# DLRM tower: a ninth table on chip for the last two blocks, and five tiles of table 21 gathered by SyncE

## The chip, the cores and the metric

The kernel runs on one core of a Trainium2 chip. The metric is the device time of one execution in microseconds (us); less is better. The kernel is written engine by engine: TensorE (PE) multiplies, VectorE (DVE) and ScalarE (ACT) work elementwise, GpSimd (POOL) issues indirect DMAs, SyncE (SP) issues plain DMAs. Each engine runs its own list of instructions in order, and waits on semaphores are written by hand.

## What is computed

For each of 2048 samples, 26 embedding rows of 128 numbers are looked up by the sample's ids (tables of 125000, 12500, 1250 or 1000 rows), the sample's dense row is added as the 27th feature, all pairs of features are multiplied, and a small network follows:

```python
e = jnp.stack([tbl_0[ids[:, 0]], tbl_1[ids[:, 1]], ..., tbl_25[ids[:, 25]]], axis=1)
combined = jnp.concatenate([e, r_dense_x[:, None, :]], axis=1)
interact = jnp.einsum('bfd,bgd->bfg', combined, combined)
z = interact[:, _TRIU_I, _TRIU_J]                    # 351 pairs of the 27 features
h = jnp.concatenate([z, r_dense_x], axis=1)          # 479
h = jnp.maximum(h @ W_top1 + b_top1, 0.0)            # 512
h = jnp.maximum(h @ W_top2 + b_top2, 0.0)            # 256
y = h @ W_top3
```

## The kernel before, in words

**Tiles and blocks.** The samples lie in 16 tiles of 128, two tiles to a block, so there are eight blocks s = 0 to 7 with tiles (s,0) and (s,1).

**Two ways to a feature.** Eight features, all of tables with 1000 rows, are looked up on TensorE: their tables lie on chip, each as a high and a low part of 8 chunks of 125 rows (`table_hi`, `table_lo`). VectorE builds a one-hot of the ids against each chunk (`build`, L858, eight compares at L879), and TensorE multiplies chunk by one-hot (`lookup_part`, L428, L445): 8 matmuls with the high part and 8 with the low for one feature and block. A lookup is cut in four parts of 4 matmuls. Two one-hot buffers exist, so the one-hot k waits for the lookup k-2. The other 18 features are gathered: GpSimd issues one indirect DMA for each feature and tile (L395), which writes 128 rows into `rows[:, t]`; those of (s,t) start when the tile (s-1,t) is drained.

**Table 21 by number.** For the tiles (3,1), (5,1) and (7,1), table 21 isn't gathered by GpSimd. SyncE loads 16 row numbers at a time into registers (L356) and issues one plain DMA a row (L360) into `rows_by_row`, which has two places. One load and its 16 rows are called a batch here; a tile takes eight.

**Filling.** TensorE transposes the gathered rows into three PSUM banks, group by group (`rows_fill`, L455, matmuls at L472; six groups of up to four features), ScalarE drains each bank into `features`. Group 4 is [21, 23, 25], group 5 is [4], group 2 is [20, 22, 24, dense].

**A block on TensorE** (`superblock`, L595): fills of (s,0), among them the dense half of layer 1 (L518) and the transposes of z of the block before (`z_fill`, L478); the second half of L518, which waits for `zT_lo`; layer 1 (L524); the grams of (s,0) (L501) with four lookups of block s+1 between them (`gram_beside_lookups`, L587: two parts behind each gram group); fills of (s,1) with layer 2 (L535) between them; z of (s,0); the grams of (s,1) with the other four lookups. z goes PSUM, ScalarE (`high_z`), VectorE (`low_z`, L927), back to TensorE as `zT_hi` and `zT_lo`.

**SyncE's order** (L364 to L371) is a loop over steps (s,t), s = 1 to 7:

```python
wait_drained(sp, s - 1, ROWT[t][-1])
load_dense(t, s * 2 + t)
if s < SUPER - 1:
    spread_ids(s + 1, t)
    load_rows(BY_ROW_BLOCKS[(s - 1) // 2], 2 * ((s - 1) % 2) + t)
```

So a step (s,t) is issued while the block s-1 runs. `spread_ids(u, half)` (L333) copies the ids of four on-chip features of block u to all partitions; it overwrites those of the block before and waits until that block's four one-hots are built (`onehot_built`). `load_rows` issues two batches.

**The start.** SyncE loads the ids once for the gathers (`gather_ids`), and then again in six strided pieces in the order in which tiles lie in `features` (`ids_raw`, L310); the table loads follow. VectorE casts the second copy, TensorE transposes it, ScalarE stores it for the spreads. The tables are split in high and low parts as they land.

## Time and profile before

| | |
|---|---|
| time, median of 3 runs | 396.85 us (396.52 to 397.24) |
| the profiled execution's own time | 396.85 us |
| its span | 395.1 us (395.06) |
| PE busy | 361.6 us, 92% |
| POOL busy | 281.6 us, 71% |
| ACT busy | 247.1 us, 63% |
| DVE busy | 208.8 us, 53% |
| DMA | 30.45 MB, 77 GB/s mean |

The span runs from the first to the last instruction of the program; the execution's own time is 1.8 us longer. A matmul's end in the trace is modelled and overlaps the next one's start, so the time of a row of matmuls is read from the start of one group to the start of the next. SPq rows are DMA issues of SyncE, which count as busy time of no engine. The granted TensorE clock is 1.00 in all stretches.

### The profile page before, as it was taken

The numbers are of one execution on the slowest core, as the hardware profiler recorded it, in microseconds if no ns is written. First come the engines' busy times: TensorE is split into PE (matmuls) and PEld (weight loads), VectorE is DVE, ScalarE is ACT, GpSimd is POOL, SyncE is SP. The second block draws the span as 40 slices with busy tenths as digits, with TensorE's granted clock in tenths as the row PEclk, the third lists the DMA queues.
The fourth block names the chain that finished last, engine by engine and source line by source line (L and its number), as shares of the span: only waits on it lengthen the run. The fifth ranks groups of instructions, "written<-read, shape, count | busy, mean of one in ns | idle before, by whom it ended". The sixth has DMA issues, their size and how long they took to land. (4 is left out here: it accounts for less than half of the span.)

```text
span 395.1 us, 9211 instructions
## 1 busy us (share of the span) xinstructions
PE 361.6 (92%) x2910; PEld 345.1 (87%) x2910; DVE 208.8 (53%) x791; ACT 247.1 (63%) x712; POOL 281.6 (71%) x292
## 2 busy tenths in 40 slices
PE   0788798999999999979999999989999999989887
PEld 0667798989998999979998999979999999979785
DVE  5896766444565447453474447463564447540344
ACT  2564666755766576656768467556767557667552
POOL 5877777777777777777777777777777777777400
PEclk9999999999999999999999999999999999999999
DMA  6985522212222221322222221312323222111100
GB/s 158 248 216 146 152 79 56 81 57 72 70 61 78 61 81 49 87 56 62 80 60 79 63 81 53 85 54 62 80 59 79 59 58 60 49 54 56 40 2 1
DMA packets 19849, 30.45 MB, mean 77 GB/s; under 512 B 8612, under 2 KB 12012, under 8 KB 19801
## 3 DMA queue, kind: packets, MB, share of 16 engines
q0 software_dynamic: 9120, 18.70, 17.9%
q1 hardware_dynamic: 10681, 11.17, 10.5%
q8 instruction: 23, 0.38, 0.4%
q14 instruction: 25, 0.20, 0.2%
HBM read 29.80 MB, written 0.05 MB: 76 GB/s over the span
## 5 line engine op out<-in xcount | busy, mean ns | idle before, releaser
L395 POOL DMA_INDIRECT rows<-in_tbl,gather_ids x285 | 280.8, 985 | 89.2 <-issue 86.6
L703 ACT ACTIVATE gram_sb<-gramp 27x104 f32<-27x104 f32 x488 | 121.6, 249 | 72.1 <-PE gramp L501 67.0
L879 DVE TENSOR_SCALAR onehot<-ids_all 125x256 fp32r<-125x256 f16 x512 | 128.0, 311 | 61.0 <-PE lookp L445 57.7
L501 PE MATMUL gramp<-features 128*123 128x104 f32 x992 | 122.7, 269 | 2.5 <-ACT features L703 2.3
L501 PEld LDWEIGHTS gramp<-features 128*123 128x123 f32 x992 | 116.3, 187 | 4.4 <-issue 4.2
L445 PE MATMUL lookp<-onehot,table_hi 125*128 125x256 f32 x512 | 79.3, 297 | 6.1 <-DVE onehot L879 6.0
L445 PE MATMUL lookp<-onehot,table_lo 125*128 125x256 f32 x512 | 75.7, 291 | 0.0
L445 PEld LDWEIGHTS lookp<-onehot,table_hi 125*128 125x128 f32 x512 | 66.8, 193 | 8.4 <-DVE onehot L879 8.4
L445 PEld LDWEIGHTS lookp<-onehot,table_lo 125*128 125x128 f32 x512 | 66.2, 193 | 0.0
L703 ACT ACTIVATE features<-fillp 128x512 f32<-128x512 f32 (+1 forms) x64 | 48.7, 761 | 2.9 <-PE fillp L472 2.1
L890 DVE STREAM_TRANSPOSE gram_sb<-gram_sb 128x832 f32<-128x832 f32 (+2 forms) x18 | 17.1, 948 | 48.5 <-issue 44.6
L472 PE MATMUL fillp<-ident,rows 128*128 128x128 f32 x192 | 31.9, 275 | 6.6 <-DMA rows<-in_tbl,gather_ids 4.2
L703 ACT ACTIVATE features<-lookp 128x512 f32<-128x512 f32 x32 | 26.1, 863 | 16.1 <-PE lookp L445 15.7
L472 PEld LDWEIGHTS fillp<-ident,rows 128*128 128x128 f32 x192 | 23.4, 141 | 11.0 <-ACT scratch L703 4.5
L703 ACT ACTIVATE features<-gramp 128x512 f32<-128x512 f32 (+3 forms) x36 | 25.2, 700 | 8.8 <-PE gramp L472 4.7
L535 PE MATMUL mlpp<-w_sb,h 128*128 128x256 f32 x112 | 28.9, 380 | 0.0
L769 ACT ACTIVATE h<-mlpp,b_sb 128x256 f32<-128x256 f32 x28 | 11.8, 471 | 26.7 <-PE mlpp L524 26.7
L524 PE MATMUL mlpp<-zT_hi,w1z_hi 126*128 126x256 f32 x84 | 24.8, 295 | 0.0
L524 PE MATMUL mlpp<-zT_hi,w1z_lo 126*128 126x256 f32 x84 | 23.5, 279 | 0.0
L524 PE MATMUL mlpp<-zT_lo,w1z_hi 126*128 126x256 f32 x84 | 23.4, 279 | 0.0
L535 PEld LDWEIGHTS mlpp<-w_sb,h 128*128 128x128 f32 x112 | 19.1, 191 | 1.4
L472 PE MATMUL gramp<-ident,rows 128*128 128x128 f32 x109 | 17.3, 275 | 2.7 <-DMA rows<-in_tbl,gather_ids 2.7
(81 smaller groups left out, 234.6 us busy)
## 6 DMA issues: line engine op xcount, KB each, us to landing
rows_by_row<-in_tbl SPq DMA_DIRECT2D x384, 0.5 KB
rows<-in_tbl,gather_ids POOLq DMA_INDIRECT x285, 2.5
ids_all<-ids_dram SPq DMA_DIRECT2D x14, 250.0 KB
features<-in_tbl SPq DMA_DIRECT2D x4, 448.0 KB
rows<-in_r_dense_x SPq DMA_DIRECT2D x16, 64.0 KB
rows<-in_tbl SPq DMA_DIRECT2D x2, 448.0 KB
w_sb<-in_W_top SPq DMA_DIRECT2D x1, 512.0 KB
scratch<-in_tbl SPq DMA_DIRECT2D x1, 448.0 KB
```

The source lines that it names most:

```text
L395: pool.indirect_dma_start(rows[:, t, SLOTS.index(f), :], None, tables[f], bass.IndirectOffsetOnAxis(ap=gather_ids[:, s * 2 + t, f:f + 1], ...
L445: last = pe.matmul(lookp[g % 2][:, j * SB:(j + 1) * SB], table[:, k, c, :], onehot[:, k % HOTS, c, :], start=(half == 0 and c == 0), stop= ...
L472: last = pe.transpose(fillp[bank][:, j * D:(j + 1) * D], src, ident[:, :])
L501: last = pe.matmul(bank[0:GW, q * 4 * GC:(q + 1) * 4 * GC], quad.rearrange("d j f -> d (j f)")[:, 0:GW], quad[:, :, 0:GC], start=True, sto ...
L524: last = pe.matmul(units(n), w[:, c, n * P:(n + 1) * P], zT[:, c, :], start=False, stop=(c == ZC - 1 and w is w1z_lo), skip_group_check=True)
L535: last = pe.matmul(mlpp[:, 0, t * N2:(t + 1) * N2], h1[:, c, t * P:(t + 1) * P], w2_sb[:, c, :], start=(c == 0), stop=(c == N1 // P - 1))
L703: return act.activation(o, i, ACT.Copy)
L769: last = act.activation(h1[:, n, :], mlpp[:, half, n % 2 * SB:(n % 2 + 1) * SB], ACT.Relu, bias=b1_sb[:, n:n + 1])
L879: last = dve.tensor_scalar(onehot[:, k % HOTS, c, :], ids_all[0:RP, g, j, :], float(c), None, ALU.is_equal)
L890: return dve.transpose(gramsT[:, :, :].rearrange("p g f -> p (g f)")[:, flat], grams[:, :, :].rearrange("p g q -> p (g q)")[:, flat])
```

## The change

The change has six parts.

- Feature 20 (a table of 1000 rows) becomes a ninth on-chip table. Its lookup is used in blocks 6 and 7 only (`LATE_FROM`); in blocks 0 to 5 it is gathered as before. The ninth table is loaded behind W_top1's rows, into the place that the third one was staged in, and is split within block 0.
- In blocks 6 and 7 a second tile's grams (those of blocks 5 and 6, where the lookups of the next block stand) have five lookups between them instead of four, three parts behind each gram group.
- Table 21 is fetched by number for five tiles, (2,0), (3,0), (4,1), (5,1) and (7,0), instead of three. Each step of SyncE issues three batches in a fixed sequence of 40. The numbers are stored times 512, as byte addresses, so that no address is computed for each row.
- The second id load goes. Ids for lookups are cast from `gather_ids`, in the plain order of tiles; where tiles lie in reverse order in `features` (blocks 1, 4 and 7) the spread is two DMAs that swap the halves.
- Table loads are then the second thing that SyncE issues. ScalarE makes a first small copy right away, and each table's high part stands ahead of the drain of its ids.
- `h2` has no buffer of its own any more; it lies in the place of the turned grams. w3 and b2 share the buffer that stages part of W_top1, and are loaded in step (1,1).

```diff
-    ONEHOT = [f for group in LOOKUPS for f in group]
+    LATE, LATE_FROM = 20, SUPER - 2
+    ONEHOT = [f for group in LOOKUPS for f in group] + [LATE]
...
-    ROW_BATCH = 16
-    BY_ROW, BY_ROW_BLOCKS = 21, [3, 5, 7]
+    ROW_BATCH, ROW_BYTES = 16, 4 * D
+    BY_ROW, BY_ROW_TILES = 21, [(2, 0), (3, 0), (4, 1), (5, 1), (7, 0)]
+    BATCHES = 3
...
+    def filled_of(g, s):
+        return [f for f in GROUPS[g] if not (f == LATE and s >= LATE_FROM)]
+
     def gathers_of(s, t, part):
-        return [f for g in PARTS[part] for f in GROUPS[g] if f != NF and not by_row(s, t, f)]
+        return [f for g in PARTS[part] for f in filled_of(g, s) if f != NF and not by_row(s, t, f)]
...
+    def hots_of(s):
+        return NO + (s >= LATE_FROM)
+
+    def hot(s, k):
+        return sum(hots_of(u) for u in range(s)) + k
+
+    def groups_of(s):
+        return NL + (s >= LATE_FROM)
+
+    def pair(s, g):
+        return sum(groups_of(u) for u in range(s)) + g
...
-        h2 = sb("h2", [P, 2, N2], fp32)
+        h2 = gram_sb[:, 1].rearrange("p f q -> p (f q)")[:, 0:2 * N2].rearrange("p (t n) -> p t n", t=2)
+        head = sb("head", [P, 2, N2], fp32)
+        w3_rows, b2_rows = head[:, 0], head[:, 1]
...
+        table_raw.append(table_raw[ROWS_PLACES])
...
-            for at, tiles in ID_RUNS:
-                sp.dma_start(ids_raw[:, at, :], ids_v[:, tiles, :]).then_inc(ids_loaded, 16)
...
+            sp.wait_ge(lo_ready, ROWS_PLACES + 1)
+            load_table(NO)
             sp.wait_ge(ids_stored, 16)
 
             def spread_ids(u, half):
 
-                sp.wait_ge(onehot_built, (u - 1) * NO + (half + 1) * HALF)
-                row = ids_dram[u * NT + half * HALF:u * NT + (half + 1) * HALF, :]
-                sp.dma_start(ids_half_of(half), bass.AP(row.tensor, row.offset, [[0, RP], [SB, HALF], [1, SB]])).then_inc(ids_spread[half], 16)
+                sp.wait_ge(onehot_built, hot(u - 1, HALF) if half == 0 else hot(u, 0))
+                row = ids_dram[u * NI + half * HALF:u * NI + (half + 1) * HALF + half, :]
+                if first_tile(u % RING) == 0:
+                    sp.dma_start(ids_half_of(half), bass.AP(row.tensor, row.offset, [[0, RP], [SB, HALF + half], [1, SB]])).then_inc(ids_spread[half], 16)
+                else:
+                    for t in range(2):
+                        sp.dma_start(ids_half_of(half)[:, :, (1 - t) * P:(2 - t) * P],
+                                     bass.AP(row.tensor, row.offset + t * P, [[0, RP], [SB, HALF + half], [1, P]])).then_inc(ids_spread[half], 16)
...
-            def load_rows(s, quarter):
-
-                n = BY_ROW_BLOCKS.index(s)
+            def load_rows(batch):
+
+                n, c = batch // (P // ROW_BATCH), batch % (P // ROW_BATCH) * ROW_BATCH
+                s, t = BY_ROW_TILES[n]
                 if n >= 2:
-                    wait_drained(sp, BY_ROW_BLOCKS[n - 2], ROWT[1][ROW_GROUP])
-                k = s * NT + NO
-                place = 1 if first_tile(s % RING) == 0 else 0
-                for c in range(quarter * P // 4, (quarter + 1) * P // 4, ROW_BATCH):
-                    _, numbers = nc.values_load_multi_w_load_instructions(
-                        row_ids[k:k + 1, place, c:c + ROW_BATCH], engines=[mybir.EngineType.SP],
-                        min_val=0, max_val=tables[BY_ROW].shape[0] - 1, skip_runtime_bounds_check_because="row numbers lie within their table")
-                    for j, number in enumerate(numbers):
-                        sp.dma_start(rows_by_row[c + j:c + j + 1, n % 2, :],
-                                     tables[BY_ROW][bass.ds(number, 1), :]).then_inc(rows_by_row_loaded[n % 2], 16)
-
+                    before, at = BY_ROW_TILES[n - 2]
+                    wait_drained(sp, before, ROWT[at][ROW_GROUP])
+                k = s * NI + NT
+                _, places = nc.values_load_multi_w_load_instructions(
+                    row_ids[k:k + 1, t, c:c + ROW_BATCH], engines=[mybir.EngineType.SP],
+                    min_val=0, max_val=(tables[BY_ROW].shape[0] - 1) * ROW_BYTES,
+                    skip_runtime_bounds_check_because="row numbers lie within their table")
+                for j, place in enumerate(places):
+                    sp.dma_start(rows_by_row[c + j:c + j + 1, n % 2, :].bitcast(u8),
+                                 by_row_bytes[bass.ds(place, ROW_BYTES)].unsqueeze(0)).then_inc(rows_by_row_loaded[n % 2], 16)
+
+            batches = iter(range(len(BY_ROW_TILES) * (P // ROW_BATCH)))
+            by_row_bytes = tables[BY_ROW].rearrange("v d -> (v d)").bitcast(u8)
...
-                        load_rows(BY_ROW_BLOCKS[(s - 1) // 2], 2 * ((s - 1) % 2) + t)
+                    if s == 1 and t == 1:
+                        sp.wait_ge(w1z_lo_ready, 1)
+                        sp.dma_start(w3_rows, bass.AP(w3.tensor, w3.offset, [[0, P], [1, N2]])).then_inc(head_loaded, 16)
+                        sp.dma_start(b2_rows, bass.AP(b2.tensor, b2.offset, [[0, P], [1, N2]])).then_inc(head_loaded, 16)
+                    for batch in itertools.islice(batches, BATCHES):
+                        load_rows(batch)
+            assert next(batches, None) is None
...
-                parts = [(k, n) for k in range(t * NO // 2, (t + 1) * NO // 2) for n in range(4)]
+                parts = [(k, n) for k in range(t * HALF, HALF if t == 0 else hots_of(s + 1)) for n in range(4)]
+                share = -(-len(parts) // GP)
                 gram(s, phase, t, (0,))
                 for g in range(1, GP):
                     gram(s, phase, t, (g,))
-                    for k, n in parts[2 * (g - 1):2 * g if g < GP - 1 else len(parts)]:
+                    for k, n in parts[share * (g - 1):share * g if g < GP - 1 else len(parts)]:
...
+                    for g in range(3, groups_of(s + 1)):
+                        drain_lookup(s + 1, after, g)
...
+            copy(first_copy[:, :], minus_row[:, :])
...
-            copy(row_ids[:, :, :], idsp.rearrange("k (t c) -> k t c", t=2)).then_inc(row_ids_ready, 1)
...
+                high_table(k)
                 if k in AT:
                     drain_ids(0, AT.index(k))
-                act.wait_ge(table_loaded[k], 32)
-                copy(table_hi[:, k], table_raw[k]).then_inc(hi_ready, 1)
+                if k == 1:
+                    act.activation(row_ids[:, :, :], idsp.rearrange("k (t c) -> k t c", t=2), ACT.Copy,
+                                   scale=float(ROW_BYTES)).then_inc(row_ids_ready, 1)
...
+                dve.wait_ge(head_loaded, 2 * 16)
+                dve.wait_ge(z_packed, (u + 1) * 2 + (u + 1 < SUPER - 1))
...
-                build(s + 1, 6)
-                build(s + 1, 7)
+                for k in range(6, hots_of(s + 1)):
+                    build(s + 1, k)
...
+            dve.wait_ge(gather_ids_loaded, 16)
+            for k, f in enumerate(ONEHOT + [BY_ROW]):
+                last = dve.tensor_copy(ids_half[:, :, k::NI], gather_ids[:, :, f].rearrange("p (s t) -> p t s", t=2))
+            last.then_inc(ids_cast, 1)
+            dve.memset(h1[:, :, :], 0.0).then_inc(w1z_zeroed, 1)
+            dve.memset(head[:, :, :], 0.0).then_inc(w1z_zeroed, 1)
             zero_pads(1)
-            dve.memset(h1[:, :, :], 0.0).then_inc(w1z_zeroed, 1)
-            dve.memset(h2[:, :, :], 0.0).then_inc(w1z_zeroed, 1)
-            dve.wait_ge(ids_loaded, 16 * len(ID_RUNS))
```

The instructions' order shows what moves at two places. The first is SyncE's step (6,0), which loads dense rows for tile (6,0). Before, it holds the dense rows, the spread of block 7's ids and two batches of rows (the second batch and most rows of the first are left out here; each row is an ISA instruction that computes its address, and its DMA):

```order
L313 DMA rows<-in_r_dense_x 128x128 [waits bank_drained0]
L337 DMA ids_all<-ids_dram 125x1024 [waits onehot_built]
L356 TENSOR_LOAD row_ids [waits bank_drained2]
L360 ISA
L360 DMA rows_by_row<-in_tbl 1x128
```

In the change the same step holds two spread DMAs and three batches:

```order
L326 DMA rows<-in_r_dense_x 128x128 [waits bank_drained0]
L359 DMA ids_all<-ids_dram 125x4x128 [waits onehot_built]
L359 DMA ids_all<-ids_dram 125x4x128
L377 TENSOR_LOAD row_ids [waits bank_drained2]
L382 DMA rows_by_row<-in_tbl 1x512 x16
L377 TENSOR_LOAD row_ids [waits bank_drained2]
L382 DMA rows_by_row<-in_tbl 1x512 x16
L377 TENSOR_LOAD row_ids [waits bank_drained2]
L382 DMA rows_by_row<-in_tbl 1x512 x16
```

A batch's rows have no instruction between them now. There is one batch more, and they stand behind the spread as before. Counted from the first step, these three are the batches 30, 31 and 32 of 40; 24 to 31 belong to tile (5,1), 32 to 39 to tile (7,0).

The second place is TensorE in the second tile of block 5, from the transpose of table 21's rows (rows_by_row) to the first lookups of block 6. Before:

```order
L472 MATMUL gramp<-ident,rows_by_row 128x128
L472 MATMUL gramp<-ident,rows 128x128 x2
L472 MATMUL fillp<-ident,rows 128x128
L535 MATMUL mlpp<-w_sb,h 128x256 x2
L478 MATMUL mlpp<-ident,scratch 126x128 x3
L501 MATMUL gramp<-features 123x104 x8
L445 MATMUL lookp<-onehot,table_hi 128x256 x8
L501 MATMUL gramp<-features 123x104 x4
L445 MATMUL lookp<-onehot,table_lo 128x256 x8
L501 MATMUL gramp<-features 123x104 x4
L445 MATMUL lookp<-onehot,table_hi 128x256 x8
```

In the change:

```order
L502 MATMUL gramp<-ident,rows_by_row 128x128
L502 MATMUL gramp<-ident,rows 128x128 x2
L502 MATMUL fillp<-ident,rows 128x128
L565 MATMUL mlpp<-w_sb,h 128x256 x2
L508 MATMUL mlpp<-ident,scratch 126x128 x3
L531 MATMUL gramp<-features 123x104 x8
L475 MATMUL lookp<-onehot,table_hi 128x256 x8
L475 MATMUL lookp<-onehot,table_lo 128x256 x4
L531 MATMUL gramp<-features 123x104 x4
L475 MATMUL lookp<-onehot,table_lo 128x256 x4
L475 MATMUL lookp<-onehot,table_hi 128x256 x8
L531 MATMUL gramp<-features 123x104 x4
```

Behind each gram group stand three parts of a lookup (12 matmuls) instead of two (8). The transpose of rows_by_row stands ahead of all of them in both.

## Rows read from the trace of the kernel before

**Rows 1.** The page: busy time by engine; costliest groups (busy, mean ns | idle before).

```profile
PE 361.6 (92%) x2910; PEld 345.1 (87%) x2910; DVE 208.8 (53%) x791; ACT 247.1 (63%) x712; POOL 281.6 (71%) x292
...
L395 POOL DMA_INDIRECT rows<-in_tbl,gather_ids x285 | 280.8, 985 | 89.2 <-issue 86.6
```

**Rows 2.** Timeline of POOL (start us, us), first and last gather of 285.

```profile
4.23 1.10 POOL L395 DMA_INDIRECT rows<-in_tbl,gather_ids  x1 [2.60 <-DMA gather_ids<-in_ids]
...
370.67 0.95 POOL L395 DMA_INDIRECT rows<-in_tbl,gather_ids  x1 [0.30 <-issue]
```

**Rows 3.** Waits of PE, whole span (total us, times, longest).

```profile
PE fillp L472 <- DMA rows<-in_tbl,gather_ids: 4.2, 6, 0.8
PE gramp L472 <- DMA rows<-in_tbl,gather_ids: 2.7, 4, 1.2
```

**Rows 4.** Timeline of PE where blocks 3, 4, 5 and 7 start: z transposes, then L518.

```profile
168.42 0.49 PE L478 MATMUL gramp<-ident,scratch 128*126 128x128 f32 x3
...
171.92 0.81 PE L518 MATMUL mlpp<-scratch,w1d 128*128 128x256 f32 x3
...
214.18 0.49 PE L478 MATMUL gramp<-ident,scratch 128*126 128x128 f32 x3
...
216.55 1.13 PE L518 MATMUL mlpp<-scratch,w1d 128*128 128x256 f32 x4 [0.36 <-DVE zT_lo L927]
...
258.90 0.49 PE L478 MATMUL gramp<-ident,scratch 128*126 128x128 f32 x3
...
261.79 1.03 PE L518 MATMUL mlpp<-scratch,w1d 128*128 128x256 f32 x4
...
349.09 0.49 PE L478 MATMUL gramp<-ident,scratch 128*126 128x128 f32 x3
...
352.00 1.03 PE L518 MATMUL mlpp<-scratch,w1d 128*128 128x256 f32 x4
```

**Rows 5.** Timeline of PE in the second tile of block 5.

```profile
285.64 0.27 PE L472 MATMUL gramp<-ident,rows_by_row 128*128 128x128 f32 x1
285.75 0.38 PE L472 MATMUL gramp<-ident,rows 128*128 128x128 f32 x2
...
289.30 1.19 PE L445 MATMUL lookp<-onehot,table_hi 125*128 125x256 f32 x8
290.33 1.00 PE L501 MATMUL gramp<-features 128*123 128x104 f32 x8
```

**Rows 6.** Timeline of ACT at the end of block 5.

```profile
302.37 0.64 ACT L703 ACTIVATE features<-lookp 128x512 f32<-128x512 f32 x1 [0.90 <-PE lookp L445]
```

**Rows 7.** Timeline of DVE: ids of block 1; fourth one-hot of block 6.

```profile
41.96 0.49 DVE L871 TENSOR_SCALAR ids_all<-ids_all,minus_row 125x1024 f16<-125x1024 f16 x1 [5.33 <-DMA ids_all<-ids_dram]
...
275.28 2.03 DVE L879 TENSOR_SCALAR onehot<-ids_all 125x256 fp32r<-125x256 f16 x8 [1.80 <-PE lookp L445]
```

**Rows 8.** Timeline of SP's issues: spreads of steps (3,1) and (6,0), rows.

```profile
161.97 0.26 SPq L337 DMA_DIRECT2D ids_all<-ids_dram  x1
...
277.34 0.26 SPq L337 DMA_DIRECT2D ids_all<-ids_dram  x1
279.05 14.62 SPq L360 DMA_DIRECT2D rows_by_row<-in_tbl  x32
```

**Rows 9.** Instructions of L356 on SP (ns min/median/max; first and last start).

```profile
L356 SPq TENSOR_LOAD <-row_ids x24: 1213/1240/1282, 53.5 to 306.7; - x24
```

**Rows 10.** Instructions of L360 on SP, same columns.

```profile
L360 SPq FUSED_REGOPS  x384: 37/37/47, 54.8 to 314.5; - x192
L360 SPq MOVE rows_by_row<-in_tbl x384: 29/29/38, 54.9 to 314.5; - x192
L360 SPq DMA_DIRECT2D rows_by_row<-in_tbl x384: 224/228/304, 54.9 to 314.6; - x192
```

**Rows 11.** DMA issues of SP with KB each and us from issue to landing.

```profile
gather_ids<-in_ids SPq DMA_DIRECT2D x1, 208.0 KB, 2.5
...
out_y<-y SPq DMA_DIRECT2D x1, 8.0 KB, 1.4
```

More of the change, by code:

```diff
@@ L81, in dlrm_tower @@
     NL = len(LOOKUPS)
-    AT = [sum(len(x) for x in LOOKUPS[:g]) for g in range(NL)]
+    LOOKUPS = LOOKUPS + [[LATE]]
+    AT = [sum(len(x) for x in LOOKUPS[:g]) for g in range(NL + 1)]
     HOTS = 2
     HALF = NO // 2
+    def hots_of(s):
[6 more added lines that the diff above has]
+        return sum(groups_of(u) for u in range(s)) + g
     assert AT[NL // 2] == HALF
@@ L114, in dlrm_tower @@
     assert QG * 4 * GC <= 512
-    assert sorted(ONEHOT + SLOTS) == list(range(F)) and all(tables[f].shape[0] == ROWS for f in ONEHOT)
+    assert sorted(ONEHOT[:NO] + SLOTS) == list(range(F)) and all(tables[f].shape[0] == ROWS for f in ONEHOT)
     ROWT = [[("rows", t, g) for g in range(len(GROUPS))] for t in range(2)]
@@ L269, in ids_half_of, with spreads_until @@
         def ids_half_of(half):
-            return ids_all[0:RP, half * NL // 2:(half + 1) * NL // 2].rearrange("p g j c -> p (g j) c")
+            return ids_all[0:RP, half * HALF:(half + 1) * HALF + half]
+        def spreads_until(s):
+            return sum(1 + first_tile(u % RING) for u in range(1, s + 1))
         def last_tile(s, t):
@@ L288, in wait_drained @@
             eng.wait_ge(bank_drained[bank], count)
-        ID_RUNS = []
-        for phase in range(RING):
-            for t in range(2):
-                count = len(range(phase, SUPER, RING))
-                at, tile = 2 * phase + t, 2 * phase + (t if first_tile(phase) == 0 else 1 - t)
-                stop = 2 * RING * (count - 1) + 1
-                ID_RUNS.append((slice(at, at + stop, 2 * RING), slice(tile, tile + stop, 2 * RING)))
         def run_of(fs):
@@ L428, in lookup_part @@
             def lookup_part(s, k, n):
-                g = max(x for x in range(NL) if AT[x] <= k)
-                j = k - AT[g]
+                g = max(x for x in range(NL + 1) if AT[x] <= k)
+                j, bank = k - AT[g], pair(s, g) % 2
                 half, c0 = n // 2, n % 2 * (CH // 2)
-                first = s == 0
+                first = s == 0 or k == NO
                 if n == 0:
-                    pe.wait_ge(onehot_half, s * NO + k + 1)
+                    pe.wait_ge(onehot_half, hot(s, k) + 1)
                     if first:
                         pe.wait_ge(hi_ready, k + 1)
-                    if j == 0 and not (first and g < 2):
-                        pe.wait_ge(lookup_drained, s * NL + g - 1)
+                    if j == 0 and pair(s, g) >= 2:
+                        pe.wait_ge(lookup_drained, pair(s, g) - 1)
                 elif n == 1:
-                    pe.wait_ge(onehot_built, s * NO + k + 1)
+                    pe.wait_ge(onehot_built, hot(s, k) + 1)
                 elif n == 2 and first:
@@ L444, in lookup_part @@
                 for c in range(c0, c0 + CH // 2):
-                    last = pe.matmul(lookp[g % 2][:, j * SB:(j + 1) * SB], table[:, k, c, :], onehot[:, k % HOTS, c, :],
+                    last = pe.matmul(lookp[bank][:, j * SB:(j + 1) * SB], table[:, k, c, :], onehot[:, hot(s, k) % HOTS, c, :],
                                      start=(half == 0 and c == 0), stop=(half == 1 and c == CH - 1))
@@ L747, in drain_lookup @@
                 n = len(LOOKUPS[g])
[L748 removed]
+                copy(dst, lookp[pair(s, g) % 2][:, 0:n * SB].rearrange("d (f t c) -> d t c f", f=n, t=2)).then_inc(lookup_drained, 1)
             def high_z(s, t):
@@ L799, in superblock @@
                     high_w1z()
-                drain_grams(s, 0, range(GP))
+                drain_grams(s, 0, range(0, 4))
+                if not mlp:
+                    high_table(NO)
+                drain_grams(s, 0, range(4, GP))
+                if not mlp:
+                    act.wait_ge(lo_ready, NT)
                 if ahead:
@@ L858, in build @@
             def build(s, k):
-                g = max(x for x in range(NL) if AT[x] <= k)
-                j = k - AT[g]
+                n = hot(s, k)
                 if s == 0:
-                    if j == 0:
-                        wait_drained(dve, 0, ("ids", g))
-                elif k % HALF == 0:
-                    dve.wait_ge(ids_spread[k // HALF], s * 16)
+                    if k in AT:
+                        wait_drained(dve, 0, ("ids", AT.index(k)))
+                elif k in (0, HALF):
+                    dve.wait_ge(ids_spread[k // HALF], spreads_until(s) * 16)
                     numbers = ids_half_of(k // HALF).rearrange("p k c -> p (k c)")
@@ L987, in superblock @@
                 build(s + 1, 2)
+                if not mlp:
+                    split(NO)
                 build(s + 1, 3)
```

105 lines of the change are left out of this document (52 added, 53 removed).

## The prediction

> **What bounds the kernel now.** I read the page's busy times first, then each engine's waits, then the timelines of TensorE, GpSimd, SyncE, VectorE and ScalarE at the places that the change touches. GpSimd looks like the bound at first sight: its 285 gathers stand one behind the other from 4.23 to 371.6 us, each 0.985 us with 0.30 us between [rows 1, 2], and GpSimd waits for nobody. But TensorE is 92% busy too [rows 1], and the table of waits says how much of its time GpSimd really costs it: 4.2 + 2.7 = 6.9 us in ten waits for gathered rows [rows 3]. The reader is to see in those rows that the two engines run nearly level, so that a gain on GpSimd is soon used up.
>
> How much of the 6.9 us can be had is less still. Every block s starts on TensorE with the fills of tile (s,0); among them stand the transposes of the last z (L478), then groups 3, 4 and 5, and then L518, which also needs zT_lo, made from that z by ScalarE and VectorE. In block 4 L518 starts 2.37 us behind the z transposes (216.55 - 214.18), released by zT_lo and not by a gather [rows 4]. I take 2.37 us as the shortest distance. In block 3 it is 3.50 us, in block 5 2.89, in block 7 2.91 [rows 4]; blocks 2 and 6 read like 4. So gathers cost 1.13 + 0.52 + 0.54 = **2.2 us** in all; the other waits lie beside the zT_lo chain. From one L518 to the next there is otherwise no idle time: TensorE sets the pace, with GpSimd 1 us behind it.
>
> **The change part by part.**
>
> *Six gathers fewer on GpSimd* (four of table 20 in blocks 6 and 7, five tiles of table 21 by SyncE where there were three): 6 x 1.29 = 7.7 us off its row of work by the end [rows 1, 2]. On the path this is worth at most the 2.2 us above.
>
> *Two more lookups on TensorE.* Eight matmul records of a lookup take 1.03 us (289.30 to 290.33 [rows 5]), a lookup of one feature is two such, so 2.0 us; blocks 6 and 7 get one each, between grams of the block before, where TensorE has no idle time: **+3.9**. Four transposes of table 20 go, 0.11 us each (285.64 to 285.75 [rows 5]): **-0.4**.
>
> *ScalarE behind these lookups.* Today it drains the last pair of a block at 302.37 [rows 6], goes on to the next block's rows and through them to zT_hi. With three parts of a lookup behind each gram instead of two, the last gram comes 1 us nearer to the block's end, and a further drain of half a pair follows it: its start on the rows is some 0.9 us later; a feature less in group 2 and short idle times take some of it. I take 0.5 us for L518 in blocks 6 and 7: **+1.0**, bounds 0 (all hidden) and 2.
>
> *SyncE's rows, and when the last one lands.* This is the term that decides. Steps of SyncE run nearly one block ahead of TensorE: step (s,t) waits until (s-1,t) is drained, loads dense rows, then spreads the ids of block s+1, which waits until VectorE has built block s's one-hots, and only then come the rows by number, three batches of 16 in each step. In this count tile (5,1) is the fourth tile, batches 24 to 31, and step (6,0) is the eleventh, batches 30 to 32. So the last 32 rows of tile (5,1) are issued in step (6,0), behind a spread that waits for the fourth one-hot of block 6. That one-hot is finished at 277.31 [rows 7] and the spread goes out at 277.34 [rows 8]; TensorE wants the tile at 285.64 [rows 5]. Before, the same tile's rows were issued two blocks ahead.
>
> The price of a row: 32 of them and one load of registers take 14.62 us [rows 8]; less 1.24 us for the load [rows 9] that is 0.418 us a row. Of it 0.037 is the FUSED_REGOPS that makes an address of a row number [rows 10] and about 0.04 the handover behind it (0.418 less the three busy parts 0.037, 0.029 and 0.228, over three). The change stores the numbers times 512, and no such instruction is in its order, so 0.340 us, a batch 1.28 + 16 x 0.34 = 6.7 us. Bounds: 0.27 if the MOVE goes as well, 0.418 if nothing is saved. Landing: 1.4 us (output) to 2.5 us (ids) [rows 11]; I take 2.0. Block 5 itself starts 0.5 us earlier (its 0.52 us of late gathers goes: two gathers fewer stand ahead of it). Then: spread at 276.8, in two DMAs now, until 277.4; two batches until 290.8; landed at **292.5**. TensorE is there at 285.64 - 0.5 = 285.1 and waits **7.4 us**. What stands behind it in its queue is the whole rest, grams of (5,1) and all of block 6; ScalarE and VectorE wait with it, and no later wait is long enough to give the time back. The net shift behind the tile is 7.4 - 0.5 = **+6.9**.
>
> The Trainium skill ("DMA: Bandwidth & Descriptors", Latency and other measured facts) puts the floor of a tensor_load at about 600 ns. The trace shows 1.24 us for 16 registers [rows 9]; by the page's floor the two batches would be 1.3 us shorter and the sum 1.3 us lower.
>
> *The other by-row tiles.* (2,0): batches 6 and 7 in step (2,0), over 10 us ahead. (3,0): its last batch 15 is the first of step (3,1), behind a spread that goes out at 161.97 today [rows 8], when the fuller step before it is just over too; dense rows and two spread DMAs 1.0, the batch 6.7, landing 1.7: 171.4, where TensorE would want the tile at 169.1. So the 1.13 us of block 3 are not had: L518 there stays near 171.9 [rows 4]. (4,1) has 8 us of slack. (7,0): batch 39 is out near 354.5, landed by 356.5; the tile is wanted near 360, because of the shift itself. SyncE's load is 3 x 6.7 + 0.9 = 21.0 us a step against 22.4 us of a TensorE tile: just under.
>
> *Block 7* gets its gathers in time: **-0.5**.
>
> *The start.* Six strided id loads go, tables and casts begin about 3 us earlier, ScalarE's function load hides. But the first one-hot of block 1 waits for its spread ids until 41.96 [rows 7], the queue ahead of that spread now has the ninth table, 512 KB, and what lead is left TensorE loses at block 3, where rows by number decide. I cost it at 0; were this cover gone it could give up to 0.5 us. The ninth table's copy (1.06 us ScalarE) and subtraction (1.23 us VectorE) lie in block 0 in idle time. h2 in the turned grams' place adds waits of VectorE on its own earlier work only, already in that order.
>
> Sum against the profiled execution: 395.06 + 6.9 + 3.9 - 0.4 + 1.0 - 0.5 = 406.0 us of span. Its own time was 396.85, which is also the median of the runs: 396.85 + 10.9 = **407.7 us**.
>
> **The rivals.**
>
> *Rows in time* (slower, less). If rows cost clearly less than 0.27 us, or the spread doesn't hold them, no wait at (5,1). Left: -0.5 (block 5), -0.5 (block 7), +3.9, -0.4, +1.0 = +3.5: **400.3 us**. Against it: the spread's release by the one-hot is in the rows, and 8 us are too few for 34 instructions of known length.
>
> *GpSimd is the pace* (faster). The tail hangs on the last gather, TensorE has room for two lookups, and rows come in time. Six gathers fewer then give 7.7 us: **389 us**. For it: the unbroken row of gathers [rows 2] and ten waits for them. It decides from the point where TensorE's idle time per block exceeds the added 2 us; it is 0 to 1.1 [rows 4]. The Trainium skill ("Perfetto Trace Analysis", DMA Optimizations) advises to balance DMAs over SyncE, ScalarE and GpSimd where generating descriptors is the bottleneck, which is this rival's case; by the waits, that condition holds for 6.9 us of the span alone [rows 3].
>
> *SyncE falls behind.* If a row still costs 0.418 us, a step takes 24.8 us against 22.4, and SyncE is some 25 us late at the last tiles: about **430 us**. Against it: the instruction is gone from the order.
>
> **How the numbers follow.** Forecast (late batch) 0.80; rows in time 0.11; GpSimd the pace 0.06; SyncE behind 0.03. The forecast's own range: row cost down to 0.27 gives -2.2, landing -0.6 to +0.6, ScalarE's term -1 to +1: 404 to 410.5. To hold 8 in 10 with the second case in it: 400 to 411. A measurement here can tell about 0.2%, 0.8 us, from no change. Faster by more than that 0.05 (the third case but for its weak end), within it 0.02, slower 0.93.
>
> **What would show it.** In the profile after: GpSimd 279 gathers, the last ending near 364; a wait of 5 to 9 us on TensorE at the by-row transpose of block 5's second tile, released by a DMA of rows_by_row; rows on SyncE 0.34 us apart; L518 2.4 us or more behind z's transposes in every block; lookups 3.9 us more. It is wrong if that wait is under 3 us, if SyncE's step starts the rows before the one-hot is built, or if TensorE shows idle time around the added lookups.

## The result, and the profile after

| | before | after |
|---|---|---|
| median (lowest to highest, runs), us | 396.71 (396.52 to 397.24, 4) | 414.26 (413.20 to 414.97, 4) |
| ratio, 95% interval | | 1.044, 1.041 to 1.046 |
| profiled execution, its span, us | 396.85, 395.06 | 414.31, 412.52 |

The change costs 17.5 us (414.26 - 396.71); 10.9 were forecast. Below are, from the page of the kernel after, its busy times, the granted clock in 40 slices, and GpSimd's group of gathers, which answer to [rows 1]:

```profile
PE 370.0 (90%) x2938; PEld 352.9 (86%) x2938; DVE 214.3 (52%) x809; ACT 247.7 (60%) x716; POOL 276.9 (67%) x286
...
PEclk9996999999999999999999999999779999999999
...
L425 POOL DMA_INDIRECT rows<-in_tbl,gather_ids x279 | 276.1, 990 | 93.3 <-issue 83.2
```

GpSimd is relieved as meant (281.6 to 276.9 us), and TensorE pays: its busy time is up by 8.4 us, partly because the clock is below full in slices 4, 29 and 30. Its table of waits (total us, times, longest), against [rows 3]:

```profile
PE gramp L502 <- DMA rows_by_row<-in_tbl: 11.3, 2, 7.7
PE gramp L502 <- DMA rows<-in_tbl,gather_ids: 6.7, 2, 6.3
...
PE fillp L502 <- DMA rows<-in_tbl,gather_ids: 1.6, 1, 1.6
```

The ten waits for gathers, 6.9 us, have become three of 8.3 us, all but 0.4 us of it in the first tile; 11.3 us for rows by number came on top. TensorE's timeline at the two by-row tiles that came late, (3,0) and (5,1), the second against [rows 5] (start us, us, engine line op out<-in xcount [idle before <-releaser]):

```profile
174.33 0.45 PE L502 MATMUL gramp<-ident,rows_by_row 128*128 128x128 f32 x1 [3.64 <-DMA rows_by_row<-in_tbl]
...
175.21 1.92 PE L548 MATMUL mlpp<-scratch,w1d 128*128 128x256 f32 x4
...
288.77 1.03 PE L565 MATMUL mlpp<-w_sb,h 128*128 128x256 f32 x4
297.51 0.45 PE L502 MATMUL gramp<-ident,rows_by_row 128*128 128x128 f32 x1 [7.70 <-DMA rows_by_row<-in_tbl]
...
298.38 1.91 PE L565 MATMUL mlpp<-w_sb,h 128*128 128x256 f32 x4
...
303.71 1.20 PE L475 MATMUL lookp<-onehot,table_hi 125*128 125x256 f32 x8
```

The transpose of (5,1) begins at 297.51, 11.87 us later than before, the first lookup behind it at 303.71, 14.41 us later [rows 5]. The 2.5 us between these two are no wait: the four matmuls of L565 take 1.91 us behind the wait and 1.03 us ahead of it. The windows show why; the seventh figure is the granted clock:

```profile
core 0: us, PE busy (x) PEld busy (x) DVE busy (x) ACT busy (x) POOL busy (x), PEclk, DMA share, GB/s
295.00:302.00 7.00, 4.49 (x18) 4.06 (x19) 0.43 (x1) 1.53 (x3) 5.41 (x6) 0.50 0.24 60
302.00:306.00 4.00, 4.00 (x31) 4.00 (x31) 3.33 (x14) 1.99 (x8) 3.06 (x3) 0.81 0.25 68
170.00:175.00 5.00, 1.36 (x11) 1.15 (x9) 3.28 (x13) 1.90 (x4) 3.78 (x4) 0.88 0.22 55
175.00:180.00 5.00, 5.00 (x32) 4.64 (x32) 1.53 (x7) 1.72 (x4) 3.94 (x4) 0.78 0.22 57
```

Behind 7.7 us in which TensorE stood still, 295 to 302 us ran at 0.50, the lower of the two levels (1.2 of 2.4 GHz). SyncE at the two places, to set against [rows 8]:

```profile
145.58 18.06 SPq L382 DMA_DIRECT2D rows_by_row<-in_tbl  x48
163.69 0.37 SPq L326 DMA_DIRECT2D rows<-in_r_dense_x  x1
164.11 1.52 SPq L359 DMA_DIRECT2D ids_all<-ids_dram  x2
167.00 9.18 SPq L382 DMA_DIRECT2D rows_by_row<-in_tbl  x22
...
277.39 0.37 SPq L326 DMA_DIRECT2D rows<-in_r_dense_x  x1
281.34 0.92 SPq L359 DMA_DIRECT2D ids_all<-ids_dram  x2
283.66 18.88 SPq L382 DMA_DIRECT2D rows_by_row<-in_tbl  x48
```

From 277.76 to 281.34 SyncE stood behind the one-hot that the spread of step (6,0) waits for, and only then came the last two batches of tile (5,1). In step (3,1) it did not stand: the three batches of the step before ended at 163.64, and dense load and spread followed at once. And the start, TensorE in tile (0,0):

```profile
27.44 0.60 PE L502 MATMUL fillp<-ident,rows 128*128 128x128 f32 x4
...
30.52 0.52 PE L502 MATMUL fillp<-ident,rows 128*128 128x128 f32 x3 [1.61 <-DMA rows<-in_tbl,gather_ids]
37.31 0.87 PE L502 MATMUL gramp<-ident,rows 128*128 128x128 f32 x3 [6.27 <-DMA rows<-in_tbl,gather_ids]
...
44.08 1.18 PE L531 MATMUL gramp<-features 128*123 128x104 f32 x9 [0.79 <-ACT features L734]
```

TensorE is at the gathered rows 4.5 us earlier than before (27.44 against 31.97), stands, and begins the first Gram product 3.5 us later (44.08 against 40.62). By block 2 the lateness is down to 1.4 us (L548, the dense half of layer 1, at 127.36; L518, the same before, at 125.98).

The shift against before, at the same instruction in both: block 2 +1.4, block 3 +3.3, block 4 +4.4, block 5 +4.0, transpose of (5,1) +11.9, lookup behind it +14.4, end of the lookups of that block +16.3, block 6 +16.4, block 7 +17.7, end of the span +17.5.

### The profile page after: what moved, and what is told of

Read it like the earlier page. It is cut to its first block and busy times, and to the rows that moved or that the text cites. A ratio compares the mean times of both kernels' runs of the same rounds, so it can differ in the third digit from the quotient of the medians.

```text
span 412.5 us, 9461 instructions
## 1 busy us (share of the span) xinstructions
PE 370.0 (90%) x2938; PEld 352.9 (86%) x2938; DVE 214.3 (52%) x809; ACT 247.7 (60%) x716; POOL 276.9 (67%) x286
## 5 line engine op out<-in xcount | busy, mean ns | idle before, releaser
L425 POOL DMA_INDIRECT rows<-in_tbl,gather_ids x279 | 276.1, 990 | 93.3 <-issue 83.2
L915 DVE TENSOR_SCALAR onehot<-ids_all 125x256 fp32r<-125x256 f16 x528 | 131.9, 312 | 65.5 <-PE lookp L475 62.2
L531 PE MATMUL gramp<-features 128*123 128x104 f32 x992 | 124.0, 271 | 2.4 <-ACT features L734 2.3
L531 PEld LDWEIGHTS gramp<-features 128*123 128x123 f32 x992 | 117.8, 189 | 4.2 <-issue 4.0
L475 PE MATMUL lookp<-onehot,table_hi 125*128 125x256 f32 x528 | 81.8, 297 | 4.2 <-DVE onehot L915 4.2
L475 PE MATMUL lookp<-onehot,table_lo 125*128 125x256 f32 x528 | 79.0, 292 | 0.0
L475 PEld LDWEIGHTS lookp<-onehot,table_hi 125*128 125x128 f32 x528 | 69.3, 194 | 6.3 <-DVE onehot L915 6.3
L475 PEld LDWEIGHTS lookp<-onehot,table_lo 125*128 125x128 f32 x528 | 68.8, 193 | 0.0
L734 ACT ACTIVATE features<-lookp 128x512 f32<-128x512 f32 (+1 forms) x34 | 27.1, 847 | 15.8 <-PE lookp L475 15.4
L565 PE MATMUL mlpp<-w_sb,h 128*128 128x256 f32 x112 | 29.8, 390 | 0.0
L565 PEld LDWEIGHTS mlpp<-w_sb,h 128*128 128x128 f32 x112 | 19.7, 196 | 1.6
```

The costliest lines, as they stand in the source:

```text
L425: pool.indirect_dma_start(rows[:, t, SLOTS.index(f), :], None, tables[f], bass.IndirectOffsetOnAxis(ap=gather_ids[:, s * 2 + t, f:f + 1], ...
L475: last = pe.matmul(lookp[bank][:, j * SB:(j + 1) * SB], table[:, k, c, :], onehot[:, hot(s, k) % HOTS, c, :], start=(half == 0 and c == 0) ...
L531: last = pe.matmul(bank[0:GW, q * 4 * GC:(q + 1) * 4 * GC], quad.rearrange("d j f -> d (j f)")[:, 0:GW], quad[:, :, 0:GC], start=True, sto ...
L565: last = pe.matmul(mlpp[:, 0, t * N2:(t + 1) * N2], h1[:, c, t * P:(t + 1) * P], w2_sb[:, c, :], start=(c == 0), stop=(c == N1 // P - 1))
L734: return act.activation(o, i, ACT.Copy)
L915: last = dve.tensor_scalar(onehot[:, n % HOTS, c, :], ids_all[0:RP, k, :], float(c), None, ALU.is_equal)
```

## The experiments

Eleven kernels. Each line of this table is measured on a chip together with the kernel before (396.5 to 396.8 us in the three groups), and the ratio is to that, as its 95% interval. Differences between two kernels below are of medians, and where the two stand in different groups some 0.3 us of them are open.

| kernel | what it is | median, us | ratio, 95% |
|---|---|---|---|
| e1_rows_first | rows ahead of the spread in two steps | 404.96 | 1.016 to 1.024 |
| e2_later_tiles | (3,1), (6,0) for (3,0), (5,1) | 400.65 | 1.007 to 1.013 |
| e3_busy_pe | transposes in the two waits | 410.14 | 1.031 to 1.041 |
| e11_one_early | (3,1) for (3,0) alone | 409.83 | 1.030 to 1.036 |
| e4_start_alone | no ninth table, old by-row tiles | 397.55 | 1.001 to 1.004 |
| e5_ninth_alone | e4 with the ninth table | 400.80 | 1.009 to 1.014 |
| e6_rows_later | e4 with five later tiles | 397.05 | 0.999 to 1.002 |
| e7_one_spread | e2, spreads undivided | 400.56 | 1.008 to 1.012 |
| e9_busy_start | e6, transposes in the start's waits | 395.80 | 0.997 to 0.999 |
| e10_three_fewer | e6, three gathers fewer in tile (0,0) | 392.74 | 0.988 to 0.992 |
| e8_rows_on_before | before, byte addresses, later tiles | 395.39 | 0.997 to 0.999 |

**The late batch.** Theory: the spread ahead of the rows makes (3,0) and (5,1) late. e1 turns the order round in the two steps:

```diff
-                    if s < SUPER - 1:
+                    if s < SUPER - 1 and (s, t) not in ROWS_FIRST:   # [(3, 1), (6, 0)]
                         spread_ids(s + 1, t)
...
                         load_rows(batch)
+                    if (s, t) in ROWS_FIRST:
+                        spread_ids(s + 1, t)
```

> The change with one edit: in SyncE's steps (3,1) and (6,0) the batches of rows are issued ahead of the spread of ids, not behind it. Theory 'the spread holds the rows': batch 31 is then out some 5 us earlier, so the wait for rows by number at tile (5,1), 7.7 us in the changed kernel, shrinks to about 2.6 us, the one at (3,0) from 3.6 to about 1.8 us, the clock dips behind them shrink too; time about 404 to 406 us (414.3 now). Rival 'the rows themselves are too slow or land late': both waits stay within 1 us of what they are, time 412 to 414 us.

SyncE's timeline in e1, then TensorE's at tile (5,1):

```profile
274.38 0.37 SPq L327 DMA_DIRECT2D rows<-in_r_dense_x  x1
276.10 18.64 SPq L383 DMA_DIRECT2D rows_by_row<-in_tbl  x48
294.79 0.94 SPq L360 DMA_DIRECT2D ids_all<-ids_dram  x2
```

```profile
289.74 0.30 PE L505 MATMUL gramp<-ident,rows_by_row 128*128 128x128 f32 x1 [3.13 <-DMA rows_by_row<-in_tbl]
```

The rows follow the dense load with nothing but the register load between, and the wait falls from 7.70 to 3.13 us (at (3,0) from 3.64 to 1.21). 9.3 us are back, of which the two waits are 7.0. The other 2.3 fit the clock: behind (3,0) it is 1.00 again in both windows, and from the transpose of (5,1) to the lookup behind it 4.96 us pass, where it was 6.20. What is left is that three batches take 18.6 us, wherever they stand. e2 gives the tiles one step more instead:

```diff
-    BY_ROW, BY_ROW_TILES = 21, [(2, 0), (3, 0), (4, 1), (5, 1), (7, 0)]
+    BY_ROW, BY_ROW_TILES = 21, [(2, 0), (3, 1), (4, 1), (6, 0), (7, 0)]
```

> The change with the five tiles of table 21 moved: (2,0), (3,1), (4,1), (6,0), (7,0). Each tile's last batch is issued a tile or more ahead of need; the number of gathers, lookups and rows is the same. Theory 'late batches are the loss, and TensorE is the pace': no wait over 1 us for rows by number, no clock dip behind blocks 3 and 5; 14 us less than the changed kernel, 399 to 401 us, still slower than the 396.7 us before. Rival 'GpSimd is the pace, six gathers fewer pay once the stalls are gone': 389 to 393 us.

No by-row wait is left, and 13.6 of the 17.5 us are gone; the rival, 389 to 393 us, is out. e11 moves (3,0) alone, to (3,1):

> The changed kernel with one tile of the five moved: (3,1) in place of (3,0); (5,1) stays. Theory: the 13.5 us that the two early tiles cost together (414.26 against 400.8 with neither) are 3 to 4.5 us for (3,0) and 9 to 10.5 us for (5,1), each with its own wait and its own clock behind it: 409.5 to 411.3 us, no wait for rows in block 3, 7.7 us of wait in block 5. Rival: the two are tied together through the queue of SyncE, so that without (3,0) the rows of (5,1) come earlier too, and the time is under 408.5 us.

```profile
PE gramp L502 <- DMA rows_by_row<-in_tbl: 7.7, 1, 7.7
```

So (3,0) costs 414.26 - 409.83 = 4.4 us and (5,1), with (3,0) out of the way, 409.83 - 400.65 = 9.2 us. The two are not quite apart: from the transpose of (5,1) to the lookup behind it 5.20 us pass in e11 and 6.20 in the change, so 1.0 of the 4.4 us is a longer slow stretch behind the same stop; why it is longer no run shows. The wait at (5,1) is 7.67 us here and was 7.70 with TensorE 3.4 us later in its work: the one-hot that releases the spread comes out of TensorE's own progress, so this wait travels with TensorE, and being earlier or later ahead of it does not change it.

**The clock.** e3 makes no row earlier, but gives TensorE work in the two waits, whose output nobody reads:

```diff
                     if by_row(s, t, f):
+                        for _ in range(DUMMIES.get((s, t), 0)):   # {(3, 0): 30, (5, 1): 66}
+                            pe.transpose(fillp[bank][:, 3 * D:4 * D], ident[:, :], ident[:, :])
```

> The change with transposes of the identity (results unused, into a free part of the bank being filled) put ahead of the two late by-row transposes: 30 at (3,0), 66 at (5,1), so that TensorE works instead of idling there. Nothing else changes, the rows arrive when they did. Theory 'the granted clock falls in the stall and costs time behind it': the clock stays at 1.00 behind both places and the time falls by 3 to 4 us, to 410 to 411 us. Rival 'the stall alone costs': 414 us, or a little more.

Windows of e3, same columns as above:

```profile
170.00:175.00 5.00, 4.83 (x44) 4.59 (x43) 3.03 (x12) 2.08 (x6) 3.78 (x4) 1.00 0.24 59
175.00:180.00 5.00, 5.00 (x42) 4.90 (x41) 1.75 (x8) 1.88 (x4) 3.85 (x4) 1.00 0.21 54
295.00:302.00 7.00, 6.85 (x56) 6.26 (x55) 3.43 (x11) 3.53 (x11) 5.23 (x6) 1.00 0.22 53
```

The clock stays at 1.00 and 4.1 us are back, while the rows come as late as before (the transpose of (5,1) begins 7.5 us behind the start of the filling); the gaps are only filled. Of the 13.6 us that the two early tiles cost by e2, 4.1 are the clock. The other 9.5 are less than the 11.3 us of waits, in part because block 3 waits for zT_lo in any case: with rows in time, in e11, the second L548 of block 3 still waits 0.63 us for it.

**The three parts apart.** e4 keeps only the new start (LATE_FROM = SUPER, the ninth table's load, copy and subtraction out, by-row tiles (3,1), (5,1), (7,1), two batches a step). The theory was that the ninth table's load ahead of the gathers' traffic makes the first tile's rows late:

> The change without its ninth table and with the by-row tiles of before ((3,1), (5,1), (7,1), two batches a step): what is left is the new start (one id load, tables first, casts from the gather ids), the swapped spreads in two DMAs, byte addresses and h2's place. Theory 'the ninth table's 512 KB in SyncE's queue make the gathered rows of tile (0,0) late': the 6.3 us wait for gathered rows at 37 us is gone or under 2 us, and the time is 394 to 397 us. Rival 'the spreads in two halves, with 256-byte pieces, clog the DMA queues': the wait stays above 4 us and the time is 397 to 399 us.

```profile
30.57 0.52 PE L500 MATMUL fillp<-ident,rows 128*128 128x128 f32 x3 [1.67 <-DMA rows<-in_tbl,gather_ids]
36.52 0.87 PE L500 MATMUL gramp<-ident,rows 128*128 128x128 f32 x3 [5.43 <-DMA rows<-in_tbl,gather_ids]
```

The theory fell: without that load TensorE stands 1.67 and 5.43 us in the same two places. The rival's numbers came (397.55 us, a wait above 4), but its cause falls with e7 below. The start alone is slower than before by 0.25%. TensorE is 1.4 us late at block 2 there (127.42 against 125.98) and 0.2 us at block 3 (172.16 against 171.92), since L548 of block 3 begins 2.4 us behind the z transposes there, and 3.5 before [rows 4]. e5 adds the ninth table to e4, e6 the five later tiles to e4:

> The start alone (e4) plus the ninth table with its two lookups; table 21 by number for three tiles as before, so that nothing waits for rows by number. Theory 'TensorE is the pace': the two lookups cost their 2 x 2.0 us less four transposes and what gather waits are left in blocks 6 and 7, so 2 to 4 us above e4 (397.6), 400 to 401 us. Rival 'the four gathers saved on GpSimd pay for it': within 1 us of e4 or below it.

> The start alone (e4) plus five tiles of table 21 by number, at (2,0), (3,1), (4,1), (6,0), (7,0); no ninth table. Only waits of TensorE for gathered rows can go: those that e4 shows in blocks 3, 4, 5, 6 and 7, as far as they lie beyond the zT_lo chain, 1 to 2.5 us; 395.5 to 396.5 us. Rival 'GpSimd is the pace': two gathers less, 2.6 us, 395 us or below.

The ninth table costs 3.25 us in all. Blocks 5 to 6 and 6 to 7 are 46.8 us from first dense matmul (L548) to first dense matmul in e5, where the others are 44.7 to 44.9: 2.0 us more each, nearly all of it the added lookup. The difference to 3.25 is late gathers that e4 still waits for in blocks 5 and 7 and e5 hardly. e6 came out 0.55 us above its range: fewer waits for gathers (0.4 rather than 4.1 us in blocks 3 to 7) give 0.5 us, since most of them lay beside zT_lo, as in [rows 4]. In e4 only blocks 5 and 7 begin L548 later than 2.4 us behind the z transposes, by 0.53 us each.

**The start.** Two further guesses. e7 takes e2 and issues each spread undivided in every block (blocks 1, 4 and 7 then look up the other tile's samples, so its output is another one):

```diff
-                if first_tile(u % RING) == 0:
+                if True:
                     sp.dma_start(ids_half_of(half), ...
```

> The change with the later tiles (e2), and every spread of ids as one DMA. The ids of blocks 1, 4 and 7 then stand in the plain order, so that the on-chip lookups of these blocks belong to the samples of the other tile; all work is the same otherwise. Theory 'the spreads in halves clog the queues at the start': the 4 to 6 us wait for gathered rows at 36 us falls below 3 us, and the time by 1 to 2 us against e2 (400.7). Rival 'the start's gathers are late because VectorE's subtractions come earlier beside them, and TensorE arrives 4.5 us earlier': the wait stays above 4 us, the time within 0.8 us of e2.

The rival held; TensorE stands 2.36 and 4.88 us. The spreads in two halves take 3.96 and 4.23 us of SyncE's queue between 29 and 44 us in the kernel after, but the halving is not what the first tile waits for, and in e7 the second whole spread takes 4.54 us in the same stretch. Then GpSimd, whose timeline in the kernel after reads

```profile
4.29 1.10 POOL L425 DMA_INDIRECT rows<-in_tbl,gather_ids  x1 [2.67 <-DMA gather_ids<-in_ids]
5.70 0.94 POOL L425 DMA_INDIRECT rows<-in_tbl,gather_ids  x1 [0.30 <-issue]
6.94 2.22 POOL L425 DMA_INDIRECT rows<-in_tbl,gather_ids  x1 [0.30 <-issue]
...
28.23 0.96 POOL L425 DMA_INDIRECT rows<-in_tbl,gather_ids  x1 [0.30 <-issue]
29.49 1.56 POOL L425 DMA_INDIRECT rows<-in_tbl,gather_ids  x1 [0.30 <-issue]
31.36 0.95 POOL L425 DMA_INDIRECT rows<-in_tbl,gather_ids  x1 [0.30 <-issue]
```

and VectorE's beside it

```profile
29.01 1.23 DVE L1013 TENSOR_TENSOR table_lo<-gram_sb,table_hi 125x1024 fp32r<-125x1024 f32 x1
```

The 18 gathers of tile (0,0) go out one behind the other, mostly 0.95 us each, 1.56 us where a subtraction of a table's halves falls into one, and 2.22 us for the third, beside a memset and a subtraction. The subtractions begin 4.5 us earlier than before (7.19 against 11.66), so more of the gathers are long, and the 18th is issued at 31.36 against 29.63. The Trainium skill ("Trainium Architecture — The Big Picture", What this means for kernel authors) says that among the engines only VectorE and GpSimd contend in SBUF, for a pair of ports that one of them holds at a time; the trace agrees with that, with 0.6 us more for a gather that meets a subtraction. e10 takes three of the 18 away (the rows of three other features stand in for theirs, so its output is another one), e9 leaves them and fills the waits with 12 and 44 transposes as e3 does:

```diff
+    STAND_INS = {21: 17, 23: 18, 25: 19}
...
-                    src = rows[:, t, SLOTS.index(f), :]
+                    stand_in = STAND_INS.get(f, f) if s == t == 0 else f
+                    src = rows[:, t, SLOTS.index(stand_in), :]
```

> As e6_rows_later (397.05 us), but tile (0,0) gathers three tables fewer (features 21, 23, 25; TensorE transposes the rows of 17, 18, 19 in their place, so this tile's output is another one). Theory: GpSimd's own pace sets the start: its gathers are issued one behind the other, 1.25 to 1.87 us apart while VectorE splits the tables, so the last one of tile (0,0) is issued at about 28 us rather than 32.3, lands by 33.5, and the first Gram product begins 3 to 4.5 us earlier, at 39.5 to 41 us; the time is 393.0 to 394.5 us. Rival: what the rows wait for is the traffic of the tables, weights and row numbers on the DMA engines, which is as long as before: the last gather of the tile lands at 36 us or later, the first Gram product begins at 43 us or later, and the time is above 396 us.

> The change's start without the ninth table and with the five later by-row tiles (as e6_rows_later, 397.05 us), in which TensorE makes 12 and 44 transposes of the identity matrix that nobody reads, in the two places of tile (0,0) where it would otherwise stand 1.6 and 5.4 us for gathered rows. Theory: the granted clock of 0.50 in 31 to 41 us, behind those stops, costs the start 1 to 1.5 us of its own: the clock stays at 1.00, the eight lookups behind the stop take 1.28 us rather than 1.87, the first Gram product begins at 42.5 to 43 us rather than 44.04, and the time is 395.6 to 396.3 us. Rival: the start is bound by the rows' arrival and what follows catches up anyway: the clock is 1.00, but the time stays within 0.4 us of 397.05.

TensorE in e10:

```profile
30.55 0.52 PE L503 MATMUL fillp<-ident,rows 128*128 128x128 f32 x3 [1.65 <-DMA rows<-in_tbl,gather_ids]
...
32.46 0.30 PE L503 MATMUL fillp<-ident,rows 128*128 128x128 f32 x1 [1.06 <-DMA rows<-in_tbl,gather_ids]
...
38.91 1.29 PE L532 MATMUL gramp<-features 128*123 128x104 f32 x10 [0.78 <-ACT features L735]
```

Three gathers fewer bring the first Gram product 5.1 us forward (44.04 in e6) and the time down by 4.3 us, 0.3 us below the range: the start is bound by GpSimd's row of gathers, 4.4 us shorter now, and what follows it, and TensorE's head start of 4.5 us is worth nothing. Part of the 4.3 us is the clock, which was 0.82 and 0.84 in the windows from 30 to 40 us here. And windows of e9:

```profile
30.00:35.00 5.00, 5.00 (x48) 5.00 (x47) 2.05 (x9) 1.61 (x4) 3.88 (x4) 1.00 0.35 80
35.00:40.00 5.00, 3.91 (x35) 3.71 (x33) 0.48 (x1) 1.21 (x2) 3.99 (x4) 1.00 0.90 223
```

Against 0.64 and 0.50 in e6 in these two windows the clock is 1.00 in both; the first Gram product comes at 42.72, and the time falls by 1.25 us to 395.80. Against e9, with the clock full, the three gathers of e10 are worth 3.1 us. What the new start costs is best read from e6 against e8 below, which have the same by-row tiles: 397.05 - 395.39 = 1.7 us, so the clock is most of it. In e4 it shows as 0.8 us only, since waits for late gathers took up the rest.

**A version that beats both.** e8 leaves the kernel before as it is, its start too, and takes of the change only what paid: numbers in bytes and five by-row tiles where three were, each a step later where the change had it too early.

```diff
-    BY_ROW, BY_ROW_BLOCKS = 21, [3, 5, 7]
+    ROW_BYTES = 4 * D
+    BY_ROW, BY_ROW_TILES = 21, [(2, 0), (3, 1), (4, 1), (6, 0), (7, 0)]
+    BATCHES = 3
```

> The kernel before with SyncE's part alone: byte addresses and five tiles by number at (2,0), (3,1), (4,1), (6,0), (7,0), three batches a step; start, spreads, lookups and h2 as before. Theory 'TensorE is the pace, 2.2 us of gather waits are all that can be had': 1.5 to 2.5 us below before, 394.3 to 395.3 us, L518 at 2.4 us behind the z transposes in every block. Rival 'SyncE or DMA load costs as much': 396.5 us or more.

It takes 395.39 us (394.81 to 396.62, 12 runs), 0.2% below the kernel before, 4.6% below the change, and 0.1 us above the range. L525, the line that was L518, begins 2.4 us behind the z transposes in every block from 1 to 7. Of the 2.2 us of late gathers [rows 4] the profiled spans give 1.9 (393.13 against 395.06), the medians 1.1 (396.49 beside it).

## Why the prediction missed

The direction was right, and so was the mechanism of the one wait that was counted. The size was not: 414.3 is outside 400 to 411. The step that failed is the price of a stop. It was taken as its length alone, at one tile, and the second late tile was put at nothing. By its steps:

- **Wait for the rows of (5,1), 7.4 us**: measured 7.70. The count of batches, the spread ahead of them and its release by the one-hot are as put. The absolute times were not: the spread went out at 281.3 (forecast 276.8), the rows were in by 297.5 (292.5). Both are late by about what TensorE was late, so the wait itself came out near. The step also adds up wrongly by 0.3: rows out at 290.8 and its 2.0 us to land give 292.8, and a wait of 7.7.
- **Behind a wait nothing was counted. This is the step that failed most.** By e3 the slower clock behind the two late tiles costs 4.1 us. In the trace 2.5 us of it stand behind (5,1), where the shift grows from 11.87 to 14.41 at a granted clock of 0.50.
- **(3,0): "L518 there stays near 171.9"**: it began at 175.21, and the tile costs 4.4 us by e11, for which the sum had nothing. The step had the rows in at 171.4; they came at 174.3. The spread went out at 164.11, 2.1 us later than before: the three batches of the step before ended at 163.64, and the one-hot was built at 163.77 (161.56 + 2.21). The two spread DMAs took 1.52 us, where 0.6 was put. The rest is the landing.
- **Start at 0, at most a gain of 0.5**: 1.4 us late by block 2, 0.8 us by e4's median, 1.7 by e6 against e8. The cover named was a lead that is lost at block 3; there was no lead to lose. The head start bought two stops and a slower clock (e9: 1.25 us), and the subtractions that came earlier with it slowed the gathers that set the pace (the 18th is issued 1.7 us later).
- **Lookups +3.9, transposes -0.4, ScalarE +1.0, late gathers -0.5 twice, 3.5 together**: 3.25 by e5, which is partly luck. Block 6 follows at 46.8 rather than 44.8 us, which is the lookup, so ScalarE's +1.0 was not there: from the end of block 5's lookups to block 6 the shift grows by 0.05 us, where 0.5 was put. Nor do the four transposes show as a gain; in both blocks those of z wait 0.27 us for VectorE, which they did not before.
- **A row 0.340 us**: 48 rows and two register loads took 18.88 us. With 1.25 us for a load, (18.88 - 2.5) / 48 = 0.341. The load of 16 registers took 1.14 to 1.38 us in all 40 cases. The prediction weighed the floor of 600 ns of the Trainium skill ("DMA: Bandwidth & Descriptors", Latency and other measured facts); no load here came near it, and with it the sum would have been another 1.3 us too low.
- **Last gather near 364**: it began at 369.72, since GpSimd waits for drained tiles (7.4 us in five waits), and these are late with TensorE.
- **Rivals**: rows in time (400.3) is what e2 and e5 are, 400.65 and 400.80. Its condition was wrong for these two tiles, and that its sum fits is partly luck: it has ScalarE's 1.0, which was not there, and lacks the start. GpSimd as the pace is false from block 1 on and true in the first tile. SyncE did not fall behind for good (rows at 0.34 us), but in step (3,1) it had no slack left.

The miss is 17.5 - 10.9 = 6.6 us. Taken one after another from before to after, the runs give the start 0.8 (e4), the ninth table 3.25 (e5), the move of the by-row tiles -0.15 (e2), (5,1) 9.2 (e11) and (3,0) 4.4. They add up to 17.5 because each is measured from the one before, so the sum is no proof of the parts. The forecast had 0, 3.5, 0, 7.4 and 0. Cut the other way, 4.1 us of the miss is the clock behind the two stops.

What stays open: why the last gathers of tile (0,0) need 4.6 to 6.3 us from the end of their issue to the point where TensorE goes on (29.49 + 1.56 to 37.31 in the kernel after, 26.35 + 1.56 to 32.46 in e10), when the median of all gathers is 2.6. Neither the ninth table nor the divided spreads explain it, and no run emptied the queues behind them. Open is also what sets how long the clock stays low: behind the stop at (5,1) it cost 2.5 us in the change and 1.5 us in e11, where the stop was as long.

## What to carry to other kernels

A wait on TensorE has two prices, its own length and the slower clock behind it; here 4.1 of the 13.6 us that two late tiles cost, in places where a transfer is late by a fixed order. When a batch is issued behind an instruction that waits for the consumer's own progress, the wait doesn't shrink if the consumer is early or late, so give the transfer its step ahead rather than hope for slack. And before an engine is given a head start, look at who feeds it: a start bound by GpSimd's row of gathers gains nothing from earlier lookups, and loses where the earlier work slows the gathers.

## What the hardware showed beyond the forecast

Stops of 4.6 to 7.7 us were followed by work at a granted clock of 0.50, and one of 3.64 us by a mean of 0.78 in a window of five us; with transposes in the stops there was none of it (e3, e9). The length of one stop does not tell it all: in e1 one of 1.21 us was followed by 1.00, while in e10 two of 1.65 and 1.06 us close together were followed by 0.82 and 0.84 in windows of five us.

Two DMAs that spread half a row each took 0.92 and 1.52 us of SyncE's queue in steps (6,0) and (3,1), where a whole one took 0.26 us [rows 8]. In the busy start both kinds are long: 3.96 and 4.23 us for the two pairs of halves in the kernel after, 0.26 and 4.54 us for the two whole ones in e7. A gather on GpSimd takes 0.95 us alone and 1.56 us beside a subtraction on VectorE.
